# The last adapter layer moved into the last attention steps, with its low-rank product taken for two batches at a time

### What does this kernel compute?

```python
x = x + L0(x, ...)                  # linear layer, gated low-rank experts
x = x + L1(x, ...)                  # linear layer, low-rank adapter of rank 32
x = x + L2(x, ...)                  # attention over a paged cache
# L3
base_out = einsum('bti,oi->bto', x, W) + b
A, Bm = lora_As[adapter_mapping], lora_Bs[adapter_mapping]
lora_out = einsum('btr,bro->bto', einsum('bti,bir->btr', x, A), Bm)
x = x + base_out + lora_out * SCALING   # SCALING = 2
```

### What was edited?

The last layer's block goes. Its operations stand in `ending()`, one list for each engine, which replaces the last steps of the attention pipeline (steps 63 to 65). Batches 0 and 1 are placed between the matmuls of these steps, batches 2 to 7 behind them. The A product of two batches is one set of matmuls with 256 columns. The sum is made in `resid` itself and stored from there. The adapters are loaded by SyncE, with ids read into a register, and split by GpSimd ahead of the last step's normalising. The last layer's weights take four pieces in place of eight.

```diff
-W_AR, W_BASE0, W_BASE1, W_BASE3 = 0, KC * AR, W_O, W_O
+W_AR, W_BASE0, W_BASE1, W_BASE3 = 0, KC * AR, W_O, 0
+
+LAST_B, LAST_A, LAST_X = 2048, 3200, 3712
...
-        lora_layer(nc, sem, locals(), "l3", 1, R3, W_BASE3, out)
...
-    for n in range(N_IT - PEELED, N_IT + 2):
+    for n in range(N_IT - PEELED, N_IT - 1):
...
+    raw_a = Wraw[:, 0:B * KC * R3]
+    raw_b = KV[:, 0, 0:KCT, 0:D]
+    last_parts = lambda at, n: (WH[:, at:at + n], WL[:, at:at + n])
+    last_A, last_B = last_parts(LAST_A, KC * P), last_parts(LAST_B, DM)
+    select = v["select"][:, 1, :]
+    last_banks = SP[0][:, 0:DM], SP[0][:, DM:2 * DM]
+
+    def row(k):
+        return resid[:, k, :]
+
+    def last_x(k):
+
+        if k // 2 % 2 == 0:
+            return X[:, k % 2, 0, :], X[:, k % 2, 1, :]
+        return last_parts(LAST_X + (k % 2) * DM, DM)
+
+    def last_x_pair(p, c):
+        if p % 2 == 0:
+            return [X[:, :, part, c * T:(c + 1) * T] for part in range(2)]
+        return [t.rearrange("p (a n) -> p a n", a=2)[:, :, c * T:(c + 1) * T] for t in last_parts(LAST_X, 2 * DM)]
+
+    def low_parts(k):
+        at = (k % 4) * T
+        return QTP[:, 0, 0, at:at + T], QTP[:, 0, 1, at:at + T]
+
+    def low_bank(k):
+        return q_bank[:, (k % 2) * T:(k % 2 + 1) * T]
...
-                if 0 <= i.c < N_IT - 1 or not i.fixed:
+                if 0 <= i.c < N_IT - PEELED or not i.fixed:
...
+            sp.wait_ge(v["last_ids_in"], 16)
+            sp.wait_ge(w_split, N_IT - PEELED + 1)
+            sp.wait_ge(kT_done, N_IT - 1)
+            for b in range(B):
+                a = sp.value_load(v["last_ids"][0:1, b:b + 1], min_val=0, max_val=v["a3"].shape[0] - 1)
+                sp.dma_start(raw_a[:, b * KC * R3:(b + 1) * KC * R3],
+                             v["a3"][bass.ds(a, 1), :, :].rearrange("a p n -> p (a n)")).then_inc(last_a_in, 16)
+                sp.dma_start(raw_b[b * R3:(b + 1) * R3, :, :], v["b3"][bass.ds(a, 1), :, :]
+                             .rearrange("a r (t n) -> (a r) t n", t=KCT)).then_inc(last_b_in, 16)
+            for k in range(B):
+                sp.wait_ge(last_done, k + 1)
+                sp.dma_start(v["out"][k, :, :], row(k)).then_inc(stored, 16)
+            sp.wait_ge(stored, 16 * B)
...
-            pool.wait_ge(kT_done, N_IT - 1)
-            pool.wait_ge(v_split, N_IT - 1)
-            load_last_adapters(pool, v)
-            split_adapters(pool, v, 1, R3, last_adapters(v)[:, B * KC * R3:B * KC * R3 + DM], v["adapters3_in"],
-                           a_free=(scored, REP * N_IT), b_free=(pv_done, KT * N_IT))
+            pool.wait_ge(o_proj, N_IT - B)
+            pool.wait_ge(last_a_in, 16 * B)
+            hi, lo = (t.rearrange("p (c b r) -> p c b r", c=KC, b=B) for t in last_A)
+            v["split"](pool, hi, lo, raw_a.rearrange("p (b c r) -> p c b r", b=B, c=KC), last_high, 1)\
+                .then_inc(last_split, 1)
+            pool.wait_ge(last_b_in, 16 * B)
+            hi, lo = (t.rearrange("p (t n) -> p t n", t=KCT) for t in last_B)
+            v["split"](pool, hi, lo, raw_b, last_high, 2).then_inc(last_split, 1)
+            for h in range(REP):
+                normalise(Step(0, N_IT - 1), h)
+            for k in range(B):
+                pool.wait_ge(last_xT, k + 1)
+                pool.tensor_tensor(row(k), row(k), v["biasb"][:, :], ALU.add).then_inc(biased, 1)
...
+            def last_x_high(k):
+                act.wait_ge(last_xT, k + 1)
+                if k < 2:
+                    act.wait_ge(q_proj, N_IT)
+                    act.wait_ge(kv_proj, N_IT)
+                elif k >= 4:
+                    act.wait_ge(last_base, k - 2 - k % 2)
+                act.activation(last_x(k)[0], turn_bank, ACT.Copy).then_inc(last_xT_high, 1)
+
+            def last_low_high_part(k):
+                act.wait_ge(last_low, k // 2 + 1)
+                if k < 4:
+                    act.wait_ge(scored, REP * (N_IT - 1))
+                else:
+                    act.wait_ge(last_base, k - 3)
+                act.activation(low_parts(k)[0], low_bank(k), ACT.Copy, scale=select[:, k:k + 1]).then_inc(last_low_high, 1)
+
+            def ending():
+                now, last, before = (Step(0, N_IT - 1 - d) for d in range(3))
+                o(before)
+                pT(last, 0)
+                pT(last, 1)
+                last_x_high(0)
+                exp(now, 0)
+                exp(now, 1)
+                pT(last, 2)
+                last_x_high(1)
+                exp(now, 2)
+                pT(last, 3)
+                exp(now, 3)
+                last_low_high_part(0)
+                last_low_high_part(1)
+                pT(last, 4)
+                v_high_part(now)
+                o(last)
+                for t in range(4):
+                    pT(now, t)
+                last_x_high(2)
+                pT(now, 4)
+                last_x_high(3)
+                o(now)
+                for k in range(2, B, 2):
+                    last_low_high_part(k)
+                    last_low_high_part(k + 1)
+                    if k + 2 < B:
+                        last_x_high(k + 2)
+                        last_x_high(k + 3)
...
+            def last_x_low(k):
+                dve.wait_ge(last_xT_high, k + 1)
+                dve.tensor_tensor(last_x(k)[1], turn_bank, f32(last_x(k)[0]), ALU.subtract).then_inc(last_xT_split, 1)
+
+            def last_low_low(k):
+                dve.wait_ge(last_low_high, k + 2 - k % 2)
+                dve.scalar_tensor_tensor(out=low_parts(k)[1], in0=low_bank(k), scalar=select[:, k:k + 1],
+                                         in1=f32(low_parts(k)[0]), op0=ALU.mult, op1=ALU.subtract)\
+                    .then_inc(last_low_split, 1)
+
+            def last_add(k):
+                dve.wait_ge(biased, k + 1)
+                dve.wait_ge(last_base, k + 1)
+                dve.tensor_tensor(row(k), last_banks[k % 2], row(k), ALU.add).then_inc(last_done, 1)
+
+            def ending():
+                now, last, before = (Step(0, N_IT - 1 - d) for d in range(3))
+                v_low_part(last)
+                mask_max(now, 0)
+                o(before)
+                negative_max(now, 0)
+                pT(last, 0)
+                mask_max(now, 1)
+                negative_max(now, 1)
+                pT(last, 1)
+                last_x_low(0)
+                mask_max(now, 2)
+                negative_max(now, 2)
+                inverse(now, 0)
+                pT(last, 2)
+                last_x_low(1)
+                mask_max(now, 3)
+                negative_max(now, 3)
+                inverse(now, 1)
+                pT(last, 3)
+                inverse(now, 2)
+                inverse(now, 3)
+                last_low_low(0)
+                last_low_low(1)
+                o_add(before)
+                pT(last, 4)
+                o(last)
+                v_low_part(now)
+                last_add(0)
+                for t in range(4):
+                    pT(now, t)
+                last_x_low(2)
+                o_add(last)
+                pT(now, 4)
+                last_x_low(3)
+                o(now)
+                last_add(1)
+                o_add(now)
+                for k in range(2, B, 2):
+                    last_low_low(k)
+                    last_low_low(k + 1)
+                    for d in range(2):
+                        if k + 2 < B:
+                            last_x_low(k + 2 + d)
+                        last_add(k + d)
...
+            def last_transpose(k):
+                if k == 0:
+                    pe.wait_ge(qT_split, N_IT)
+                else:
+                    pe.wait_ge(last_xT_split, k)
+                pe.wait_ge(o_added, N_IT - B + k + 1)
+                for c in range(KC):
+                    last = pe.transpose(turn_bank[:, c * T:(c + 1) * T], row(k)[:, c * P:(c + 1) * P], ident[:, :])
+                last.then_inc(last_xT, 1)
+
+            def last_times_a(p):
+                pe.wait_ge(last_xT_split, 2 * p + 2)
+                if p == 0:
+                    pe.wait_ge(last_split, 1)
+                    pe.wait_ge(q_mults, N_IT)
+                    pe.wait_ge(q_stats, N_IT)
+                else:
+                    pe.wait_ge(last_low_split, 2 * p)
+                both = q_bank[:, 0:2 * T].rearrange("p (a n) -> p a n", a=2)
+                for c in range(KC):
+                    last = matmul3(pe, both, [t[:, c * P:(c + 1) * P] for t in last_A], last_x_pair(p, c), c == 0,
+                                   c == KC - 1)
+                last.then_inc(last_low, 1)
+
+            def last_times_w(k):
+                if k < 2:
+                    pe.wait_ge(masked, REP * N_IT)
+                else:
+                    pe.wait_ge(last_done, k - 1)
+                pe.wait_ge(last_xT_split, k + 1)
+                for c in range(KC):
+                    at = W_BASE3 + c * DM
```

(150 more changed lines are left out.)

9 lines of the change are left out of this document (2 added, 7 removed).

### Where does the old version spend its time?

How to read it: one execution, slowest core, us unless ns; L and a number is a source line. 1 busy time by engine, 2 the same in 40 slices (tenths; PEclk the granted TensorE clock), 3 DMA queues, 4 the chain that set the end, 5 groups by cost and what they waited for, 6 DMA issues and landing times. The chain is left out here.

```text
span 1328.2 us, 28325 instructions
## 1 busy us (share of the span) xinstructions
PE 1259.1 (95%) x7408; PEld 1090.6 (82%) x7408; DVE 1007.1 (76%) x2280; ACT 769.1 (58%) x2027; POOL 850.8 (64%) x1093
## 2 busy tenths in 40 slices
PE   2889599999999999999999999999999999999979
PEld 2777488888888888888888888888888888888757
DVE  6844377888888888888888888888888888887623
ACT  3225366666666666666666666666666666666512
POOL 3532376666777777777677677777777777677531
PEclk9889799999999999999999999999999999999989
DMA  5124323322222222223222222322222332222001
GB/s 207 44 65 149 128 82 90 92 86 75 88 87 87 91 91 91 81 87 90 91 86 77 86 87 87 91 91 90 84 86 89 91 91 82 76 87 72 20 21 56
DMA packets 50506, 114.59 MB, mean 86 GB/s; under 512 B 8680, under 2 KB 18800, under 8 KB 50480
## 3 DMA queue, kind: packets, MB, share of 16 engines
q1 hardware_dynamic: 35088, 75.55, 16.9%
q0 software_dynamic: 12624, 34.10, 9.9%
q10 hardware_dynamic: 2768, 4.62, 1.0%
HBM read 107.94 MB, written 6.30 MB: 86 GB/s over the span
## 5 line engine op out<-in xcount | busy, mean ns | idle before, releaser
L596 POOL DMA_INDIRECT KV<-in_kv_cache,rows x256 | 253.5, 990 | 112.5 <-issue 62.1
L1105 ACT ACTIVATE PH<-PP 128x512 fp32r<-128x512 f32 x320 | 190.5, 596 | 208.8 <-PE MA L72 111.8
L1023 POOL TENSOR_SCALAR S<-S,rinv 128x640 f32<-128x640 f32 x256 | 206.0, 805 | 133.4 <-DVE rinv L1217 131.9
L1202 DVE CUSTOM_DVE_ANT_0 S<-SP,mask 128x640 f32<-128x640 f32 x256 | 209.7, 819 | 44.4 <-PE SP L72 32.3
L1096 ACT ACTIVATE S<-S,nbias,rstd 128x640 f32<-128x640 f32 x256 | 234.8, 917 | 4.8 <-DVE nbias L1211 4.8
L1221 DVE TENSOR_TENSOR PL<-PP,PH 128x512 fp32r<-128x512 f32 x320 | 218.1, 682 | 20.5 <-ACT PH L1105 13.7
L1360 PEld LDWEIGHTS PP<-ident,S 128*128 128x128 f32 x1280 | 155.6, 141 | 37.1 <-DVE PL L1221 1.8
L1360 PE MATMUL PP<-ident,S 128*128 128x128 f32 x1280 | 181.4, 272 | 2.0 <-DVE PL L1221 1.1
L70 PE MATMUL SP<-KTP,QTP 128*128 128x320 f32 x512 | 169.6, 331 | 2.7 <-DVE mx L1202 1.9
L70 PE MATMUL SP<-WH,X 128*128 (+1 forms) x352 | 152.3, 433 | 8.1 <-DMA X<-x_parts 8.0
L1211 DVE SCALAR_TENSOR_TENSOR nbias<-mx,rstd 128x1 f32<-128x1 f32 x256 | 157.7, 616 | 2.5
(11 more groups left out here) (194 smaller groups left out, 2919.3 us busy)
## 6 DMA issues: line engine op xcount, KB each, us to landing
X<-x_parts SPq DMA_DIRECT2D x64, 512.0 KB, 4.0
Wraw<-in_W SPq DMA_DIRECT2D x69, 320.0 KB, 3.3
mask<-mask_rows SPq DMA_DIRECT2D x64, 128.0 KB, 3.3
KV<-in_kv_cache,rows POOLq DMA_INDIRECT x256
x_parts<-KTP SPq DMA_DIRECT2D x8, 512.0 KB, 3.3
S<-in_xT ACTq DMA_DIRECT2D x8, 256.0 KB, 2.9
resid<-in_x ACTq DMA_DIRECT2D x1, 2048.0 KB, 9.8
out<-S SPq DMA_DIRECT2D x8, 256.0 KB, 2.0
```

Of the source, the lines that this page charges most:

```text
L596: pool.indirect_dma_start(v["KV"][:, half, t, :], None, v["kv_cache"], bass.IndirectOffsetOnAxis(ap=v["rows"][:, half, t:t + 1], axis=0))\
L1023: pool.tensor_scalar(S[:, j.half, h, :], S[:, j.half, h, :], rinv[:, j.half, h:h + 1], 1.0, ALU.mult, ALU.mult).then_inc(probs, 1)
L1105: act.activation(P_parts(t)[0], pT_banks[t % 2], ACT.Copy).then_inc(p_high, 1)
L1202: dve.tensor_tensor_reduce(out=halves(S[:, j.half, h, :]), in0=halves(score_bank)[:, :, 0:NK // 2], in1=halves(mask[:, j.half, :]), scale=1.0,
```

### How long did it take before?

| | |
|---|---|
| time, median of 3 runs | 1330.4 us (1328.68 to 1331.95) |
| the profiled execution | its own time 1330.01 us, span 1328.2 us, mean granted clock 0.98 |
| TensorE busy | 1259.1 us, 95% of the span |
| VectorE, GpSimd, ScalarE busy | 1007.1, 850.8, 769.1 us |
| attention's last matmul | starts at 1270.79 us |
| last layer, first transposes | start at 1277.55 us |
| last step's normalising on GpSimd | starts at 1248.20 us, after 5.72 us of waiting |
| nine adapter gathers, start to landing | 1256.42 to 1269.91 us |
| adapter split on GpSimd, four operations | 0.62, 1.27, 0.62, 1.26 us |
| SyncE's mask and weight loads, issue to landing | 3.3 us median |
| SyncE's stores of the output | 2.0 us median |
| last add on VectorE | starts at 1324.97 us |

### Did it help?

Faster: a run takes 1.4% less time than it did.

The changed kernel takes 1310.84 us (median of 4 runs, 1309.74 to 1312.01), the kernel before 1329.76 us beside it: a ratio of 0.9856, 95% interval [0.9839, 0.9873], or 18.9 us. The prediction said 1311.8 us.

What follows compares the result with a forecast made beforehand. TensorE was taken to bound the kernel. Savings of 6.4 + 5.6 + 4.6 + 3 less 1 us of delays gave 18.6 us, hence 1311.8 us predicted, range 1307 to 1319.

Steps and rivals of the forecast that it cites:

- The pause: TensorE between the attention block and the last layer's block: 6.4 us until the first transposes would go.
- The slow first batch: Last layer's first batch: 10.9 us against a steady 5.25; 5.6 us go if TensorE never pauses long enough to lose its clock.
- The A product for two batches: Last layer on TensorE: twelve 256-column matmuls take 1.42 us for two batches, against 1.29 for one; saves 4.6 us.
- Gaps filled: Last attention steps: work of batches 0 and 1 drops into 4.7 us of TensorE gaps, 3 us taken as filled.
- new delays: VectorE and ScalarE get about 1 us more per batch between their attention work, in fixed order; charged 1 us.
- The adapter split hides: GpSimd's 3.8 us adapter split moves ahead of the last step's normalising, where GpSimd waited 5.7 us, so should hide.
- The way to slower: Sixteen adapter loads land serially, some 53 us, delaying GpSimd's last normalising: 31 us lost, about 1343 us; slower by over 0.3%: 0.04.

### Why was the prediction right, and how its terms came out?

**The main cause.** The kernel gained because TensorE, which sets the time, no longer stops between attention and the last layer, and so keeps its clock. Before, it stood still for 6.4 us there (last projection over at 1271.2 us, first transposes at 1277.55) and then ran at a granted clock of 0.50, the lower of its two levels (1.2 of 2.4 GHz), until 1286.6 us; the first batch took 10.9 us where a steady one takes 5.25. Together that is 12 us of the 18.9 measured. Windows of the kernel before (stretch, length, busy time of PE, PEld, DVE, ACT and POOL, PEclk, DMA share, GB/s):

```profile
1271.02:1277.55 6.53, 0.16 (x1) 0.00 (x0) 0.84 (x2) 0.68 (x2) 3.08 (x4) 0.90 0.00 0
1277.55:1286.60 9.05, 7.64 (x28) 6.51 (x29) 1.10 (x3) 1.57 (x4) 2.12 (x2) 0.50 0.00 1
```

In the changed kernel there is no pause and the clock stays at 1.00. The pause and the low clock come back when the parts of the change are taken back: with all four undone (last layer in its own block, late adapters, no interleaving, A product batch by batch) TensorE stopped for 6.2 us, ran at 0.50 for 12.5 us behind that, and the stretch from the first scores of step 63 to the last add took 85.6 us, against 83.4 before and 64.2 in the changed kernel. That kernel's time is 0.9991 [0.9982, 1.0001] of the time before, but this agreement is in part luck: its longer last stretch is made up for by steps ahead of step 63, which it reached at 1234.6 us where a kernel with only the weight pieces dropped, on the same chip, reached it at 1239.2. What makes them shorter is open.

The Trainium skill (TensorE: Matmul & The Clock Gate, "What's actually happening") says that TensorE's default is the low clock and that activity releases it. The trace of the kernel before agrees: 0.50 behind the pause, 1.00 again from 1286.6 us on under steady work.

**The pause, 6.4 us: right in size, and it has two owners.** The prediction took it as one term. With the last layer in its own block but the adapters loaded early, TensorE stopped for 1.2 us; with the adapters late as well it stopped for 6.3 us. So in these rebuilt kernels five of the six us were the adapters' late arrival and the split behind it, not the change of block. For the kernel before this is carried over, as no run loads its adapters early; its own trace shows the split ending at 1273.8 us, 2.6 us behind attention's last matmul, ScalarE's first copy of x starting 3.1 us behind the split, and the first transposes 0.7 us later. From the first scores of step 63 to the last add, late adapters cost 6.2 us and the block of its own 5.2 (72.6 us against the 67.4 of a kernel with the same work behind attention in one block, which is 70.2 less the 2.7 us that a chance fall of the clock cost in its profile).

**The slow first batch, 5.6 us: right, a little high.** The prediction took the first batch's 10.9 us less a steady batch's 5.25. Of the difference 0.4 us are the second batch's transposes, which fall into that stretch too and stay. The 5.3 us that went are a wait of 1.4 us for VectorE behind the first transposes and about 3.9 us of the low clock: from 1240.4 to 1304.6 us the changed kernel's profile shows a clock of 1.00 throughout.

**The A product for two batches, 4.6 us: right, slightly low.** Taken back alone it lengthened the stretch from the first scores of step 63 to the last add by 5.0 us. The two profiles say the same: at the full clock and without waits the last layer takes 42.1 us before (1288.44 to 1324.97, and 5.6 for the first batch with the second's transposes) and 37.1 after. Twelve 256-column matmuls take 1.43 us and serve two batches, and twelve of 128 columns take 1.29 us for one, so half the columns save next to nothing.

**Gaps filled (3 us) less new delays (1 us): right.** From the first scores of step 63 attention took 29.45 us before (1241.57 to 1271.02). In the changed kernel the last layer's matmuls take 37.1 of the 64.2 us from the first scores to the last add, counted from each start to the next, so 27.1 us are left for attention and its waits: 2.3 us less, where the net of the two terms was 2. The idle time that the profile shows fell by only 1.2 us (from 4.1 to 2.95); the rest shows as shorter distances between the starts of attention's matmuls. Since busy time is modelled, these may be short stops that no wait records; that is not shown. The filling is worth 3.2 us by the kernel with the first two batches' products put behind attention, which leaves 0.9 us for the new delays. The largest of these is a wait of 1.9 us at the second batch's transposes. They use the same bank as the first batch's, and VectorE takes the low part out of it only behind a score maximum, a bias and a split of probabilities that attention needs.

**The adapter split hides: right.** GpSimd splits the adapters from 1241.3 to 1245.8 us and then still waits 4.0 us for the next row sums. SyncE issued the sixteen loads from 1220.1 to 1233.8 us, each landing in about 2 us (medians 1.8 and 2.2). The way to slower that the prediction named, sixteen loads landing one after the other in 53 us, did not occur.

Measured so, the terms are 6.5 us for the pause (1271.02 to 1277.55), 5.3, 5.0 and 2.3, together 19.1 of the 19.2 us that the stretch from the first scores of step 63 to the last add became shorter in the two profiles. Step 63 also starts 1.1 us earlier, and that is no effect of the change that the runs can show: the dropped weight pieces alone gave 1.0002 [0.9992, 1.0011], the lead builds up over steps whose code is the same, and kernels that differ only in the last steps reached step 63 anywhere from 1234.6 to 1240.4 us.

Moving a load to another engine's queue is not what paid. Issuing nine indirect gathers took GpSimd 11.2 us (1256.42 to 1267.59), and issuing sixteen plain loads takes SyncE 13.8 us; the gain is that SyncE is free to do it 36 us earlier. With SyncE's loads made late the pause was back at 6.3 us. The Trainium skill (DMA: Bandwidth & Descriptors, "Latency and other measured facts") gives about 0.6 us to first byte for loads of SyncE's kind against 1 us for GpSimd's; no run here shows a first byte by itself, and a difference of that size is small beside 36 us.

### What carries over to other kernels?

Before a stage boundary is blamed for a pause, look at what the waiting engine's suppliers do in it: with the last layer in its own block the boundary cost 1.2 us, and late loads and splits five more. A pause of the bounding engine is paid twice where it costs the clock, so count the low-clock work behind it as well (about 3.9 us beside 6.4 here). When work of a next stage is woven into a pipeline, give its transposes a bank that no in-order helper has to empty behind the old chain; that was the longest wait that the change brought in. And when kernels are compared by their times, look in the traces at what lies ahead of the changed part too: here kernels that differ only in their last steps reached these up to 6 us apart.

### What did the runs show of the hardware?

- The clock does not fall at the same place in each execution. After the same 1.9 us wait, behind the same matmuls, TensorE kept a granted clock of 1.00 in the changed kernel and in the one with the A product taken batch by batch, and fell to 0.50 for some 7 us (until 1248.0) in the kernel with two batches moved behind attention, which cost it 2.7 us. The Trainium skill (TensorE: Matmul & The Clock Gate, "What's actually happening") says that the gate judges activity by windows that run freely, so that the point where the clock changes varies from run to run; these three traces agree, though they are few.
- A float32r matmul of 128 columns follows its neighbour after 0.11 us, one of 256 after 0.12 and one of 512 after 0.23 at the full clock. Below 256 columns the time hardly falls. At the low clock 128 and 256 columns both take 0.21 us.
- The same small instruction can take very different times in kernels with the same code around it. VectorE's bias of a score group, 128x1 elements, took 648 ns on average from 400 to 1200 us in the kernel before and 600 in the changed one, but 369 to 445 ns in the four kernels that reached step 63 at about 1235 us. No run isolates what it waits for.
